# A graph-network kernel whose head is put in another order

## The chip, the cores and the metric

The kernel runs on the 8 cores of one Trainium2 chip, as one launch. Each core has TensorE (matmuls into PSUM), VectorE, ScalarE, GpSimd and SyncE (SP), which work through their own instruction lists and wait on each other by semaphores, and 16 DMA engines. The metric is device time in microseconds (us), of the slowest core; less is better.

## The reference

Inputs are x (8192 x 256), a dense 0/1 adjacency adj (8192 x 8192, float32), h0, a (512 x 1) and temp (5 numbers). Cut to what matters:

```python
h = maximum(layernorm(x), 0)
f1, f2 = h @ a[:256], h @ a[256:]
att = where(adj > 0, leaky_relu(f1 + f2.T, 0.2), -9e15)
U = softmax(att, axis=1); P = 0.5 * U
prop = U @ h; rowsum = sum(U * P, axis=1); xi = h * rowsum[:, None]
coe = sigmoid(temp)
feat = shrink(coe[2] * (prop - xi) + (1 - coe[2]) * (h + prop - xi), 1e-6)
pu = U @ feat
odd = coe[0] * (feat - coe[3] * pu) + (1 - coe[0]) * h0
even = pu + (feat - coe[3] * pu) * rowsum[:, None]
out = x + coe[1] * even + (1 - coe[1]) * odd
```

So there is a layer norm of every row, two dot products per row (f1 and f2), and then two products with the masked softmax matrix ("hops"), for which the whole adjacency is read.

## The kernel before

A core takes one half of the rows (4096) and a quarter of the 256 features (64). It needs h, f1 and f2 of all 8192 rows, so every core does the whole layer norm: 64 tiles of 128 rows, in 8 groups of 8 tiles (`XG`). This is the head. After it the adjacency comes as 256 halves of a chunk, 1 MB each, through 5 slots (`adjb`).

For a chunk, ScalarE makes an edge byte of each entry (`step_edge`, L407), VectorE compares a row of f1 with -f2 of each column tile (`compare`, L653; the row stands on all partitions, in `f1row`), joins both (`encode`, L659) and makes two fp8 masks (`masks`, L667 and L669), and TensorE multiplies masks with weights in `w1` (L801, L803). `w1` comes from h and exp(f2) in `value` and `rest` (VectorE) and `high` and `lower` (ScalarE). The last four blocks of rows add the second hop.

In the head, for a group g of tiles:

- SP loads x of the group into one of 4 slots (`load_x`, L300). A slot is free when TensorE's transposes, VectorE's dot products and GpSimd's copy of the group that was in it are done. The two halves of a, and temp, are loaded ahead of x.
- VectorE runs `norm_stats` (8 statistics L521, 8 aggregations L524, L527), ScalarE the square root (`deviations`, L394), VectorE the chain of six small operations on 8 columns (`norm_scales`, L539 to L544), each of which waits for the one before.
- ScalarE normalizes and rectifies 8 tiles in place (L416).
- GpSimd copies the core's own 64 features to `h_own` (L862) and adds them up over the groups (L865, L867).
- Of every four tiles, TensorE does the f1 and f2 of two (a pair: `transpose_pair` L745, ScalarE's `copy_ht` L400, `dot_pair` L755) and VectorE those of the other two (`dots`, L557, whose product goes to `junk`, in the f1 row slots).

VectorE's order is: scales of g, statistics of g + 1, dots of g - 1. `copy_ht` for the pairs of g - 1 stands between ScalarE's rectifiers of g. TensorE runs the dots of a pair four pairs behind its transposes.

Behind the eight groups the dots are gathered (L573), the maximum of f2 is taken over all rows with two small TensorE steps (L599 to L605, L766, L769), and ScalarE does the exponentials (L433 to L437). Before them it has the exponential for temp (L425), the first four edge halves (`step_edge(0)` and `(1)`) and the copy of the transposed f1 (L430), which SP writes to DRAM (L357) and reads back, spread over the partitions, for the first two row blocks (L313). SP issues four halves of the adjacency behind the last x, and the rest after the spreads, each when a slot is free (L305, L306). VectorE does `value(0)`, `rest(0)`, the mean of h (L641), `value(1)` and then the first compare.

## Time and profile before

| | us |
|---|---|
| median of 3 runs | 1099.39 |
| lowest and highest run | 1094.16 and 1099.68 |
| span of the profiled execution, slowest core (core 4) | 1102.9 |
| spans of the 8 cores | 1093.7 to 1102.9 |
| VectorE busy | 989.1 (90% of the span) |
| TensorE busy | 819.5 (74%) |
| ScalarE busy | 609.5 (55%) |
| GpSimd busy | 503.6 (46%) |
| DMA mean rate | 271 GB/s |

The profile shows one execution, on its slowest core, with times from the span's start. The shares are averages over stages of different kinds: the head (to about 108 us, with few adjacency transfers), the blocks of the first hop, the blocks that add the second hop, and a last part without adjacency. Busy time of different engines overlaps. Of the profiled execution itself the page gives the span alone, with no device time beside it.

### The profile page before, as it was taken

The page shows a single profiled execution, that of the slowest core. Times are in us where ns is not written, and L with a number is a line of the kernel's source. Part 1 is how long each engine was busy: PE and PEld are TensorE (multiplying, and loading weights), DVE is VectorE, ACT ScalarE, POOL GpSimd, SP SyncE. Part 2 cuts the span into 40 slices and gives each one's busy share as a digit, 9 for nine tenths or more (in the row PEclk, how much of TensorE's full clock was granted, in tenths as well). Part 3 has the DMA queues.
Part 4 walks back from the last instruction along what each step waited for, and adds up shares of the span by engine and source line. Part 5 has one row for each costly group of instructions (what it writes and reads, how often), then busy time and mean ns, then how long its engine had stood idle before and what let it go on. Part 6 is the DMA issues. An engine that isn't in the chain of part 4 may idle for free.

```text
span 1102.9 us, 31095 instructions; the slowest of 8 cores (1093.7 to 1102.9 us)
## 1 busy us (share of the span) xinstructions
PE 819.5 (74%) x12488; PEld 797.9 (72%) x12488; DVE 989.1 (90%) x1771; ACT 609.5 (55%) x467; POOL 503.6 (46%) x608
## 2 busy tenths in 40 slices
PE   1454576755875776586659787988898899999886
PEld 0454576655764776586659787988898899999786
DVE  4996999979987999898988999999999999994766
ACT  2558788756665666565655565555655556630001
POOL 0220000186028403810381756758584738585765
PEclk9999988997988798789879998999999899999999
DMA  6262999999999999999997999999998979951121
GB/s 162 81 225 60 326 336 337 322 318 338 335 337 325 323 335 313 337 331 328 313 326 240 313 346 309 324 296 335 291 334 269 336 240 341 324 189 40 40 92 55
DMA packets 50480, 298.54 MB, mean 271 GB/s; under 512 B 5856, under 2 KB 8992, under 8 KB 16544
## 3 DMA queue, kind: packets, MB, share of 16 engines
q1 hardware_dynamic: 50336, 296.54, 82.5%
q8 instruction: 99, 1.62, 0.6%
q14 instruction: 45, 0.37, 0.1%
HBM read 289.41 MB, written 7.11 MB: 269 GB/s over the span
## 4 chain that ended last, share of the span: by engine, by line
DMA 31%; DVE 31%; PE 16%; ACT 9%; issue 8%; POOL 3%; DVEq 0%; ACTq 0%; SPq 0%; POOLq 0%
DMA adjb<-adj 30%; DVE cmp L653 14%; ACT edge L407 6%; DVE code L659 6%; PE acc L781 4%; PE acc L783 4%; DVE m L669 4%; PE acc L803 3%; PE acc L801 3%; DVE f1row L557 2%; ACT w L416 2%; DVE sums L626 1%; DMA w<-x 1%; DVE sums L636 1%; PE acc L755 1%
## 5 line engine op out<-in xcount | busy, mean ns | idle before, releaser
L801 PE MATMUL acc<-w,m 128*128 128x132 f16 x4096 | 538.1, 229 | 209.8 <-DVE m L669 199.0
L407 ACT ACTIVATE edge<-adjb,small 128x2048 fp8e4<-128x2048 f32 x256 | 508.6, 2002 | 285.0 <-DMA adjb<-adj 256.2
L801 PEld LDWEIGHTS acc<-w,m 128*128 128x128 fp8e4 x4096 | 424.7, 104 | 226.3 <-issue 226.3
L803 PE MATMUL acc<-w,m 128*128 128x132 f16 x4096 | 538.5, 232 | 0.2 <-issue 0.2
L653 DVE TENSOR_SCALAR cmp<-f1row,nodes 128x512 uint8<-128x512 f32 (+1 forms) x768 | 472.9, 684 | 0.0
L803 PEld LDWEIGHTS acc<-w,m 128*128 128x128 fp8e4 x4096 | 414.2, 101 | 0.4 <-issue 0.4
L659 DVE TENSOR_TENSOR code<-edge,cmp 128x1024 uint32<-128x1024 uint32 x128 | 172.9, 1351 | 35.7 <-ACT edge L407 35.1
L888 POOL TENSOR_TENSOR sums<-sums,low 128x528 f32<-128x528 f32 (+1 forms) x12 | 26.9, 2238 | 323.3 <-ACT low L474 323.3
L781 PE MATMUL acc<-w,m 128*128 128x128 f16 x1360 | 156.6, 219 | 2.2 <-issue 2.2
L783 PE MATMUL acc<-w,m 128*128 128x128 f16 x1360 | 156.6, 219 | 0.0
L781 PEld LDWEIGHTS acc<-w,m 128*128 128x128 fp8e4 x1360 | 133.0, 98 | 2.4 <-issue 2.4
L783 PEld LDWEIGHTS acc<-w,m 128*128 128x128 fp8e4 x1360 | 132.9, 98 | 0.0
L667 DVE TENSOR_SCALAR m<-code 128x1024 uint32<-128x1024 uint32 x128 | 102.3, 799 | 3.3 <-PE acc L783 3.1
L669 DVE TENSOR_SCALAR m<-code 128x1024 uint32<-128x1024 uint32 x128 | 101.0, 789 | 0.0
L781 PE MATMUL acc<-w,um 128*128 128x128 f16 x688 | 79.9, 221 | 8.1 <-DVE um L696 5.9
L783 PE MATMUL acc<-w,um 128*128 128x128 f16 x688 | 79.9, 221 | 0.0
L781 PEld LDWEIGHTS acc<-w,um 128*128 128x128 fp8e4 x688 | 67.8, 99 | 10.2 <-issue 10.0
L694 DVE TENSOR_SCALAR um<-pk 128x256 uint32<-128x256 uint32 x86 | 40.0, 465 | 37.1 <-PE acc L783 33.4
L783 PEld LDWEIGHTS acc<-w,um 128*128 128x128 fp8e4 x688 | 67.9, 99 | 0.3 <-issue 0.3
L489 ACT ACTIVATE sums<-acc 128x512 f32<-128x512 f32 x16 | 9.6, 600 | 103.7 <-PE acc L783 63.8
L745 PE MATMUL acc<-ident,w 128*128 128x128 f32 x64 | 17.4, 428 | 53.0 <-ACT w L416 53.0
L897 POOL TENSOR_TENSOR nodes<-nodes,small 128x4 f32<-128x4 f32 (+1 forms) x12 | 9.9, 825 | 96.0 <-DVE small L684 96.0
(141 smaller groups left out, 810.5 us busy)
## 6 DMA issues: line engine op xcount, KB each, us to landing
adjb<-adj SPq DMA_DIRECT2D x256, 1024.0 KB, 14.0
w<-x SPq DMA_DIRECT2D x8, 1024.0 KB, 8.8
mask_scratch<-pk SPq DMA_DIRECT2D x23, 256.0 KB, 16.2
pk<-mask_scratch SPq DMA_DIRECT2D x23, 256.0 KB, 2.9
f1row<-f_scratch SPq DMA_DIRECT2D x4, 512.0 KB, 11.3
f1row<-f_scratch SPq DMA_DIRECT2D x8, 256.0 KB, 10.0
xh<-x_own SPq DMA_DIRECT2D x8, 128.0 KB, 9.0
xh<-h_own SPq DMA_DIRECT2D x8, 128.0 KB, 10.2
```

Source lines behind the costliest of these rows:

```text
L407: act.activation(edge[:, c % 2, i % 2 * (CH // 2):(i % 2 + 1) * (CH // 2)].bitcast(F8), adjb[:, i % ADJ_SLOTS, :], ACT.Sigmoid, bias=step_ ...
L416: act.activation(xs[:, g % X_SLOTS, i, :], xs[:, g % X_SLOTS, i, :], ACT.Relu, bias=nbias[:, t:t + 1], scale=rstd[:, t:t + 1]).then_inc(S[ ...
L653: dve.tensor_scalar(cmp[:, c % 2, k * rows:(k + 1) * rows], f1row[:, b % 2, 0:rows], thr[:, j:j + 1], CMP_BASE, ALU.is_gt, ALU.add).then_i ...
L659: dve.tensor_tensor(code[:, c % 2, :].bitcast(U32), edge[:, c % 2, :].bitcast(U32), cmp[:, c % 2, :].bitcast(U32), ALU.bitwise_and).then_i ...
L667: dve.tensor_scalar(m1[:, c % 2, :].bitcast(U32), src, M1_BITS, None, ALU.bitwise_and)\
L669: dve.tensor_scalar(m2[:, c % 2, :].bitcast(U32), src, M2_BITS, None, ALU.bitwise_and)\
L694: dve.tensor_scalar(um[:, d % 2, i, :].bitcast(U32), src, bits, None, ALU.bitwise_and)\
L781: pe.matmul(acc[:, bank, c0:c0 + 2 * FO], mask1, w2[:, j, 0, :], start=(first and t % 2 == 0), stop=False, skip_group_check=True)
L783: return pe.matmul(acc[:, bank, c0 + 2 * FO:c0 + 4 * FO], mask2, w2[:, j, 1, :], start=False, stop=(final and t % 2 == 1), skip_group_chec ...
L801: pe.matmul(acc[:, i, 0:2 * W], m1[:, c % 2, cs].bitcast(F8), w1[:, j, 0, :], start=first, stop=False, skip_group_check=True)
L803: last = pe.matmul(acc[:, i, 2 * W:4 * W], m2[:, c % 2, cs].bitcast(F8), w1[:, j, 1, :], start=False, stop=final, skip_group_check=True)
L888: then(pool.tensor_tensor(so, so, low[:, 0:it, :, :], ALU.add))
```

## The change

It re-orders the head and moves some of its work. x is loaded first, its first group in two halves, ahead of a and temp; the fifth adjacency half joins the four that are loaded ahead, and these five stand before the x of groups 4 to 7 in SP's order. The scale chain of a group is interleaved with statistics of the next. TensorE does 20 pairs instead of 16 (tiles 0, 4, 8, 12 and 14 of each 16, and the tile behind each) and VectorE the 24 other tiles. Row sums of `h_own` are a matmul with ones for each group, accumulated in PSUM, and no longer adds on GpSimd. TensorE runs dots three pairs behind the transposes. `junk` moves to another tile. The f1 of the first block's eight tiles is gathered, transposed, written and spread behind group 2, by which `load_x(5)` and later ones wait behind it on SP; the rest of f1 is copied out after the exponentials. Of the edge halves the first two stay ahead of the exponentials, the next two go behind `lower(0)`.

```diff
-DG = 4
-PAIRS = T // DG
+PAIR_TILES = [t for t in range(0, T, 2) if t % 4 == 0 or t % 16 == 14]
+PAIRS = len(PAIR_TILES)
+PE_TILES = sorted(PAIR_TILES + [t + 1 for t in PAIR_TILES])
+DOT_TILES = [t for t in range(T) if t not in PE_TILES]
-JUNK_SLOTS = 2 * IB // F
+JUNK_SLOTS = 8
+def pairs_to(t):
+    return sum(1 for t0 in PAIR_TILES if t0 < t)
+def dots_to(t):
+    return 2 * sum(1 for d in DOT_TILES if d < t)
...
         def _(sp):
-            sp.dma_start(acol[:, :, :], a).then_inc(S["a_in"], 16)
-            sp.dma_start(a_row, a_flat.partition_broadcast(P)).then_inc(S["a_in"], 16)
-            sp.dma_start(sig, temp.partition_broadcast(P)).then_inc(S["temp_in"], 16)
...
-            for g in range(X_SLOTS):
+            half_x = XG // 2
+            sp.dma_start(xs[:, 0, 0:half_x, :], x[:, 0:half_x, :]).then_inc(x_first, 16)
+            sp.dma_start(xs[:, 0, half_x:XG, :], x[:, half_x:XG, :]).then_inc(x_in[0], 16)
+            load_x(1)
+            sp.dma_start(acol[:, :, :], a).then_inc(S["a_in"], 16)
+            sp.dma_start(a_row, a_flat.partition_broadcast(P)).then_inc(S["a_row_in"], 16)
+            load_x(2)
+            load_x(3)
+            sp.dma_start(sig, temp.partition_broadcast(P)).then_inc(S["temp_in"], 16)
+            for i in range(ADJ_SLOTS):
+                load_half(i)
+            for g in range(X_SLOTS, NXG):
+                sp.wait_ge(S["tr_done"], pairs_to(XG * (g - X_SLOTS + 1)))
+                sp.wait_ge(S["vdots_done"], dots_to(XG * (g - X_SLOTS + 1)))
+                sp.wait_ge(S["own_done"], g - X_SLOTS + 1)
                 load_x(g)
-            for g in range(X_SLOTS, NXG):
-                sp.wait_ge(S["tr_done"], XG // DG * (g - X_SLOTS + 1))
-                sp.wait_ge(S["vdots_done"], XG * (g - X_SLOTS + 1))
-                sp.wait_ge(S["own_done"], 2 * (g - X_SLOTS) + 1)
-                load_x(g)
-            load_adj(0)
-            load_adj(1)
-            sp.wait_ge(S["f1_sb"], 1)
-            sp.dma_start(f1_dram, f1t).then_inc(S["f1_out"], 16)
-            sp.wait_ge(S["f1_out"], 16)
-            load_f1row(0)
+                if g == X_SLOTS:
+                    sp.wait_ge(S["f1_sb"], 1)
+                    sp.dma_start(f1_dram[0:IT], f1t[0:IT]).then_inc(S["f1_out"], 16)
+                    sp.wait_ge(S["f1_out"], 16)
+                    load_f1row(0)
+            sp.wait_ge(S["f1_sb"], 2)
+            sp.dma_start(f1_dram[IT:T], f1t[IT:T]).then_inc(S["f1_out"], 16)
+            sp.wait_ge(S["f1_out"], 32)
             load_f1row(1)
...
+            def copy_f1(n, rows):
+                act.wait_ge(S["f1_ps"], n)
+                if n == 2:
+                    act.wait_ge(S["f1_out"], 16)
+                act.activation(f1t[0:rows], acc[0:rows, 5, 0:P], ACT.Copy).then_inc(S["f1_sb"], 1)
...
-                    if i % 4 == 1 and g >= 1:
-                        copy_ht((t - XG) // DG)
+                    if i in (1, 3, 5) and ready:
+                        copy_ht(ready.pop(0))
...
+                if g == 2:
+                    copy_f1(1, IT)
+            for u in range(PAIRS):
+                if PAIR_TILES[u] // XG == NXG - 1:
+                    copy_ht(u)
+            act.wait_ge(S["const_done"], 5)
+            step_edge(0)
             act.wait_ge(S["temp_in"], 16)
             act.activation(sig, sig, ACT.Exp, scale=-1.0).then_inc(S["sig_e"], 1)
-            act.wait_ge(S["const_done"], 5)
-            step_edge(0)
-            step_edge(1)
-            act.wait_ge(S["f1_ps"], 1)
-            act.activation(f1t, acc[0:T, 5, 0:P], ACT.Copy).then_inc(S["f1_sb"], 1)
...
             act.activation(pp, pp, ACT.Exp).then_inc(S["exp_done"], 1)
+            copy_f1(2, T)
...
             lower(0)
+            step_edge(1)
             high(1)
...
-            norm_stats(0)
+            for i in range(XG):
+                norm_stat(0, i)
+            norm_means(0)
             for g in range(NXG):
-                norm_scales(g)
+                for i in range(6):
+                    norm_scale(g, i)
+                    if g + 1 < NXG and i > 0:
+                        norm_stat(g + 1, i - 1)
                 if g + 1 < NXG:
-                    norm_stats(g + 1)
+                    for i in range(5, XG):
+                        norm_stat(g + 1, i)
+                    norm_means(g + 1)
                 if g == 1:
-                    dve.wait_ge(S["a_in"], 32)
+                    dve.wait_ge(S["a_row_in"], 16)
                 if g >= 1:
-                    dots(g - 1)
-            dots(NXG - 1)
+                    for t in DOT_TILES:
+                        if t // XG == g - 1:
+                            dots(t)
+                if g == 2:
+                    dve.wait_ge(S["dots_done"], 2)
+                    dve.tensor_copy(f12_4[:, 0:2], f_first).then_inc(S["f_first"], 1)
+                    dve.wait_ge(S["vdots_done"], dots_to(XG))
+                    dve.wait_ge(S["f_first"], 1)
+                    dve.tensor_scalar(thr[:, 0:XG], f2[:, 0:XG], -1.0, None, ALU.mult).then_inc(S["f_first"], 1)
...
+            def sum_rows(g):
+                pe.wait_ge(S["own_done"], g + 1)
+                last = pe.matmul(acc[:, 4, :], ones[:, :], h_own[:, g * XG:(g + 1) * XG, :].rearrange("p t f -> p (t f)"),
+                                 start=(g == 0), stop=(g == NXG - 1))
...
+            def dots_and_sum(u):
+                dot_pair(u)
+                if u > 0 and PAIR_TILES[u] // XG != PAIR_TILES[u - 1] // XG:
+                    sum_rows(PAIR_TILES[u - 1] // XG)
             for u in range(PAIRS):
-                if u >= HT_SLOTS:
-                    dot_pair(u - HT_SLOTS)
+                if u >= 3:
+                    dots_and_sum(u - 3)
+                if u == 6:
+                    pe.wait_ge(S["f_first"], 2)
+                    pe.transpose(acc[0:IT, 5, 0:P], f1[:, 0:IT], ident[:, :]).then_inc(S["f1_ps"], 1)
                 transpose_pair(u)
-            for u in range(PAIRS - HT_SLOTS, PAIRS):
-                dot_pair(u)
+            for u in range(PAIRS - 3, PAIRS):
+                dots_and_sum(u)
...
-            pe.wait_ge(S["own_done"], 2 * NXG)
-            pe.matmul(acc[:, 4, :], ones[:, :], t1[:, :, :].rearrange("p t f -> p (t f)"), start=True, stop=True)\
-                .then_inc(S["h_sum"], 1)
-            pe.wait_ge(S["f1_sb"], 1)
+            sum_rows(NXG - 1)
+            pe.wait_ge(S["f1_sb"], 2)
...
-                hg = h_own[:, g * XG:(g + 1) * XG, :]
-                pool.tensor_copy(hg, xs[:, g % X_SLOTS, :, 0:FO]).then_inc(S["own_done"], 1)
-                pool.wait_ge(S["own_done"], 2 * g + 1)
-                if g == 0:
-                    pool.tensor_copy(t1[:, :, :], hg).then_inc(S["own_done"], 1)
-                else:
-                    pool.tensor_tensor(t1[:, :, :], t1[:, :, :], hg, ALU.add).then_inc(S["own_done"], 1)
+                pool.tensor_copy(h_own[:, g * XG:(g + 1) * XG, :], xs[:, g % X_SLOTS, :, 0:FO]).then_inc(S["own_done"], 1)
```

`norm_stat`, `norm_means` and `norm_scale` are the former `norm_stats` and `norm_scales` cut into single steps; the first statistics of group 0 wait for the first half of x alone. `sum_rows` raises `h_sum` in its last call.

## Rows read from the trace of the kernel before

**Rows 1.** view of stretches: busy us (x instructions) per engine, PEclk, DMA share, GB/s
```profile
160.00:180.00 20.00, 12.86 (x190) 12.40 (x188) 20.00 (x37) 16.06 (x13) 0.00 (x0) 0.91 1.00 336
280.00:400.00 120.00, 83.76 (x1224) 80.79 (x1225) 110.64 (x136) 76.38 (x42) 41.12 (x36) 0.89 1.00 332
```

**Rows 2.** timeline of VectorE in the head: start us, us, engine, line, operation
```profile
12.17 2.71 DVE L521 BATCH_NORM_STATS2 low<-w 128x6 f32<-128x256 f32 x8 [10.83 <-DMA w<-x]
...
17.59 0.20 DVE L539 RECIPROCAL nodes<-nodes 128x8 f32<-128x8 f32 x1 [1.69 <-ACT nodes L394]
...
33.38 0.19 DVE L539 RECIPROCAL nodes<-nodes 128x8 f32<-128x8 f32 x1
...
34.88 2.71 DVE L521 BATCH_NORM_STATS2 low<-w 128x6 f32<-128x256 f32 x8
...
38.61 0.43 DVE L557 SCALAR_TENSOR_TENSOR f1row<-w,t 128x256 f32<-128x256 f32 x1
...
41.10 1.48 DVE L557 SCALAR_TENSOR_TENSOR f1row<-w,t 128x256 f32<-128x256 f32 x1
...
42.86 0.19 DVE L539 RECIPROCAL nodes<-nodes 128x8 f32<-128x8 f32 x1
```

**Rows 3.** timeline of GpSimd, the third group's row sums
```profile
41.03 1.26 POOL L867 TENSOR_TENSOR t<-t,h_own 128x512 f32<-128x512 f32 x1
```

**Rows 4.** timeline of ScalarE, the rectifiers of one group and the next root
```profile
35.03 1.09 ACT L416 ACTIVATE w<-w,nodes 128x256 f32<-128x256 f32 x2 [4.38 <-DVE nodes L544]
...
39.45 0.20 ACT L394 ACTIVATE nodes<-low 128x8 f32<-128x8 f32 x1
```

**Rows 5.** timeline of TensorE in the head, one pair and the end
```profile
37.25 1.71 PE L755 MATMUL acc<-acol,code 128*128 128x2 f32 x8
38.82 1.09 PE L745 MATMUL acc<-ident,w 128*128 128x128 f32 x4
39.71 1.71 PE L755 MATMUL acc<-acol,code 128*128 128x2 f32 x8
...
87.43 6.83 PE L755 MATMUL acc<-acol,code 128*128 128x2 f32 x32
...
96.51 2.08 PE L773 MATMUL acc<-t,ones 128*128 128x512 f32 x2
```

**Rows 6.** timeline of ScalarE at the handover
```profile
91.55 7.68 ACT L407 ACTIVATE edge<-adjb,small 128x2048 fp8e4<-128x2048 f32 x4
...
99.41 1.28 ACT L433 ACT_TABLE_LOAD   x1
100.70 0.35 ACT L433 ACTIVATE nodes<-nodes,small 128x64 f32<-128x64 f32 x1
```

**Rows 7.** timeline of VectorE at the handover
```profile
96.95 0.15 DVE L605 TENSOR_SCALAR small<-small 128x1 f32<-128x1 f32 x1
...
107.59 2.74 DVE L653 TENSOR_SCALAR cmp<-f1row,nodes 128x1024 uint8<-128x1024 f32 x4
```

**Rows 8.** timeline of SP's queue, start us and us of issue
```profile
99.47 0.50 SPq L357 DMA_DIRECT2D f_scratch<-low  x1
...
102.19 2.65 SPq L306 DMA_DIRECT2D adjb<-adj  x3
```

**Rows 9.** view of the DMA in five stretches: moved, or issues to landing
```profile
DMA packets 652, 1.94 MB, mean 162 GB/s; under 512 B 320, under 2 KB 320, under 8 KB 448
...
w<-x SPq DMA_DIRECT2D x1, 1024.0 KB, 5.6
...
w<-x SPq DMA_DIRECT2D x1, 1024.0 KB, 8.0
...
DMA packets 454, 3.24 MB, mean 324 GB/s; under 512 B 58, under 2 KB 58, under 8 KB 58
...
f1row<-f_scratch SPq DMA_DIRECT2D x2, 512.0 KB, 6.9
```

**Rows 10.** view of stretches, one behind the head's end
```profile
116.00:120.00 4.00, 4.00 (x39) 4.00 (x38) 4.00 (x7) 3.72 (x4) 0.00 (x0) 1.00 0.98 338
```

More of the change, by code:

```diff
@@ L413, in _ @@
                 act.wait_ge(S["nb_done"], g + 1)
+                ready = [u for u in range(PAIRS) if PAIR_TILES[u] // XG == g - 1]
                 for i in range(XG):
@@ L516, in _, with norm_stat, norm_means @@
             dve.memset(step_bias, STEP_BIAS).then_inc(S["const_done"], 1)
-            def norm_stats(g):
-                dve.wait_ge(x_in[g % X_SLOTS], 16 * (g // X_SLOTS + 1))
-                for i in range(XG):
-                    dve.bn_stats(stats[:, g * XG + i, :], xs[:, g % X_SLOTS, i, :]).then_inc(S["stats_done"], 1)
+            def norm_stat(g, i):
+                if g == 0 and i == 0:
+                    dve.wait_ge(x_first, 16)
+                elif i == 0 or (g == 0 and i == XG // 2):
+                    dve.wait_ge(x_in[g % X_SLOTS], 16 * (g // X_SLOTS + 1))
+                dve.bn_stats(stats[:, g * XG + i, :], xs[:, g % X_SLOTS, i, :]).then_inc(S["stats_done"], 1)
+            def norm_means(g):
                 dve.wait_ge(S["stats_done"], XG * (g + 1))
@@ L527, in norm_stats, with norm_scale @@
                 dve.tensor_scalar(ve[:, ts], mv[:, ts, 1], EPS, None, ALU.add).then_inc(S["ve_done"], 1)
[L529 removed]
+            def norm_scale(g, i):
                 ts = slice(g * XG, (g + 1) * XG)
                 chain = S["rstd_chain"]
[L534 to L545 removed]
@@ L561, in _ @@
-            norm_stats(0)
+                if i == 0:
+                    dve.wait_ge(S["sd_done"], g + 1)
+                    dve.reciprocal(rstd[:, ts], rstd[:, ts]).then_inc(chain, 1)
+                    return
+                dve.wait_ge(chain, 5 * g + i)
+                if i == 1:
+                    dve.tensor_tensor(ytmp[:, ts], rstd[:, ts], rstd[:, ts], ALU.mult).then_inc(chain, 1)
+                elif i == 2:
+                    dve.tensor_tensor(ytmp[:, ts], ytmp[:, ts], ve[:, ts], ALU.mult).then_inc(chain, 1)
+                elif i == 3:
+                    dve.tensor_scalar(ytmp[:, ts], ytmp[:, ts], -0.5, 1.5, ALU.mult, ALU.add).then_inc(chain, 1)
+                elif i == 4:
+                    dve.tensor_tensor(rstd[:, ts], rstd[:, ts], ytmp[:, ts], ALU.mult).then_inc(chain, 1)
+                else:
+                    dve.scalar_tensor_tensor(nbias[:, ts], mv[:, ts, 0], -1.0, rstd[:, ts], ALU.mult, ALU.mult)\
+                        .then_inc(S["nb_done"], 1)
@@ new lines, in dots @@
+            def dots(t):
+                g = t // XG
+                dve.wait_ge(S["relu_done"], t + 1)
+                for k, f in enumerate((f1, f2)):
+                    n = 2 * DOT_TILES.index(t) + k
+                    if n >= JUNK_SLOTS:
+                        dve.wait_ge(S["vdots_done"], n - JUNK_SLOTS + 1)
+                    dve.scalar_tensor_tensor(junk[:, n % JUNK_SLOTS, :], xs[:, g % X_SLOTS, t % XG, :], 1.0,
+                                             a_row[:, k * F:(k + 1) * F], ALU.mult, ALU.mult,
+                                             accum_out=f[:, t:t + 1]).then_inc(S["vdots_done"], 1)
@@ L571, in _ @@
+            for t in DOT_TILES:
+                if t // XG == NXG - 1:
+                    dots(t)
             dve.wait_ge(S["dots_done"], PAIRS)
-            for k, f in enumerate((f1, f2)):
-                dve.tensor_copy(f.rearrange("p (u t) -> p u t", t=DG)[:, :, 0:2], f_ps[:, :, :, k]).then_inc(S["f_sb"], 1)
-            dve.wait_ge(S["vdots_done"], 2 * T // DG * 2)
+            dve.tensor_copy(f12_4[:, 2:], f_ps[:, 2:]).then_inc(S["f_sb"], 1)
+            dve.tensor_copy(f12_16, f_more).then_inc(S["f_sb"], 1)
@@ L576, in coefficients @@
+            dve.wait_ge(S["vdots_done"], dots_to(T))
             def coefficients():
@@ L749, in dot_pair @@
             def dot_pair(u):
+                t = PAIR_TILES[u]
+                to = f_first[:, t // 4] if t < XG else f_ps[:, t // 4] if t % 4 == 0 else f_more[:, t // 16]
                 pe.wait_ge(S["ht_done"], u + 1)
```

61 lines of the change are left out of this document (24 added, 37 removed).

## Prediction

> **What bounds the kernel now.** I read the view of stretches first, to see where which engine is full. Behind the head VectorE is busy all of 160 to 180 us and the DMA engines' share is 1.00; from 280 to 400 us the DMA share is still 1.00 and VectorE has some 8% to spare [rows 1]. So once the first chunks run, the adjacency stream is served back to back. Nothing can shorten it: it can only start sooner. The head, to about 108 us, moves little, so what the change is worth is how much sooner VectorE's first compare and the stream's restart come.
>
> Then the timelines of the head. VectorE sets the pace there: a group takes 9.48 us from reciprocal to reciprocal (33.38 to 42.86) [rows 2]. Of these 5.23 are scale chain and statistics (33.38 to 38.61) and 4.25 are eight dot products, which at 0.345 each would be 2.76. One of them lasts 1.48 us instead of 0.42 [rows 2], just when GpSimd runs its row-sum add of 1.26 us [rows 3]; another 0.4 goes the same way to GpSimd's copy. ScalarE starts its rectifiers 1.65 us after the reciprocal and is at the next square root 4.42 us later [rows 4], so it has slack. TensorE needs 1.57 us for a pair's dot products and 0.88 for its transposes (start to start), and ends at 94.26, after four queued pairs [rows 5].
>
> Last, the handover. ngmax is ready at 97.10, 2.84 after TensorE's end, but ScalarE does four edge activations (1.92 each), a copy and a table load (1.28) before the exponential at 100.70 [rows 6]. The first compare follows at 107.59; ngmax and the compare are [rows 7]. The f1 write is issued at 99.47 and the first further half of the stream at 102.19 [rows 8].
>
> **Start of the head.** x moves ahead of the three small loads, its first eighth in halves. Its full landing is the start of the first four remaining statistics: no sooner than a lone load's 5.6 us after an issue near 1.5, so 7.1 [rows 9], and no later than the present 12.1 [rows 2]. I take 8.0, nearer a lone load, since less than half of the four loads is ahead of it. From the first statistics to the reciprocal are 5.42 us now [rows 2]; four statistics (0.34 each) are past by then, so the first reciprocal is at 8.0 + 4.1 = 12.1 instead of 17.59.
>
> **A group's step.** Interleaved, the five small operations wait for no one: 0.28 to the first, then four times 0.10 + 0.34, so the bias is 2.04 after the reciprocal and the rectifiers start at 2.3 instead of 1.65. The chain hides in the statistics, but ScalarE starts 0.65 later. The dots begin at 2.04 + 0.1 + 4 x 0.34 + 1.0 = 4.5 instead of 5.23. VectorE's step is then 4.5 + 2.76 + 0.4 = 7.7 behind an even group (four tiles) and 5.9 to 6.3 behind an odd one (two). ScalarE's loop is rectifier start 2.3, seven rectifiers of 0.5 and two or three copies of 0.46, and 0.3 for root and hop: 7.0 or 7.5, and 0.4 where GpSimd's copy now meets the chain. So I take 7.7 for odd and 7.9 for even steps; the first, without dots, is 6.1. Reciprocals: 12.1, 18.2, 25.9, 33.8. The row-sum adds leave GpSimd, which takes the 1.06 us off VectorE; that is in the 7.7.
>
> **Two late loads.** Group 4's x needs group 0's slot, free at 25.9, but five halves of the adjacency (5.24 MB) are now queued ahead of it. By 12.0 us 1.94 MB had moved; of the 10.75 MB up to the end of this load 8.8 are left, at 324 GB/s 27 us, so it lands about 39.2 [rows 9]. It is needed at 34.2: a stall of 5 us in which the rectifiers of group 3 wait too, as its bias is now behind a statistic of group 4. The Trainium skill, page "DMA: Bandwidth & Descriptors", section Queues, rings and completion order, says that an engine's descriptors of one issuing queue are consumed in ring order, which speaks against these halves. The trace agrees in part: a load of x with halves issued behind it took 8.0 us against 5.6 alone [rows 9], so later transfers do mix in; in strict order it lands at the 39.2 above, alone it would be 31.5 and there would be no stall.
>
> Group 5's x is held longer. SP stands at the first block's f1 in between. TensorE reaches that transpose only after dot pairs 2 and 3, a row sum and a transposed pair: rectifiers of group 2 from 28.6, copy at 30.1, then 1.57 + 1.75 + 0.88 + 1.57 + 0.4 = 36.3; the copy ends near 36.6. Write and issue take 2.72 with two spreads' issues [rows 8] and queue behind group 4's x, so group 5's x is issued at about 40 and lands 5.6 + 1.6 (0.52 MB of f1 rows ahead of it) later, at 47.2. Bounds: 5.6, or 6.9 and 8.0 in turn [rows 9], so 45.6 to 54.9; I take 47.2, as no halves follow it. The rectifiers of group 4 start 1.9 later, at 49.2. Even with group 4's x in time this load would come within a microsecond of that. The loads of groups 6 and 7 are issued a step of 7.7 to 7.9 ahead and take 5.6: hidden, and if they took over 8.2 each would stall.
>
> **TensorE becomes the head's bound.** There are 20 pairs instead of 16, and a row sum per group of two 512-column matmuls: 2.08 us with their tail [rows 5], 1.75 start to start (bounds 1.7 and 2.08). Two groups want 5 x 2.45 + 2 x 1.75 = 15.75 us of TensorE in steps of 15.6, so after the stall it never catches up. Dot pair 7 can start when its copy ends, 49.2 + 1.5 = 50.7. From there 13 dot pairs, five row sums and ten transposed pairs lie in a row: 20.4 + 8.75 + 8.8 = 38.0, end 88.7, against 94.26: 5.6 sooner. The last rectifiers are ahead of that: reciprocals 54.4 (49.2 + 4.42 + 0.46 + 0.3), 62.1 and 70.0, so rectifiers from 71.7 to 76.8, and VectorE's last dots end soon after. The row sums cost nothing before only if TensorE had idle time; here two of them are among the last pairs, 3.5 us in the open.
>
> **Handover.** ngmax 2.84 later, exponential at 91.6. ScalarE is free by then: the last transposes end three dot pairs and a row sum (6.5) before 88.7, their copy by 83.0; table 1.28, two edges 3.84, table and sigmoid's exponential 1.5, so 89.6. That is 9.1 sooner than 100.70: 5.6 from TensorE's end and 3.5 because two edge activations and a table load leave the path. The compare goes to 98.5; its f1 rows have long landed. The second pair of edges now stands behind the first low parts (to about 102) and is done before VectorE's second encode, some 4 us later: hidden, else its lateness is paid one for one. SP's f1 write waits for the exponentials (0.9) and the copy: stream restart at 95.2, 7.0 sooner. The fifth half and 0.52 MB of f1 rows are already in, 1.57 MB at 336 GB/s [rows 1], 4.7 us. The stream thus gains 11.7, VectorE 9.1. VectorE's full first block can hold the stream back by some of the 2.6 between; its spare 8% later gives it back [rows 1]. I take 11.0. The other edits (junk in another tile, waits renamed, two copies of other shape, the f1 of eight columns) are counted at 0 to 0.5 us; VectorE's shorter steps behind odd groups hide them, and without that cover they cost what they last.
>
> **Sum.** The profiled span is 1102.9, so 1091.9 for the same execution; that span is 3.5 above the median run (1099.39). From the median: 1088.4.
>
> **Rivals.**
> (1) TensorE's clock rises in the head. Now it does not: from 116 to 120 us matmuls take 0.103 us each, the 1.2 GHz level, though the granted column shows 1.00 [rows 10]; from 160 to 180 they take 0.068, the 2.4 GHz level [rows 1]. In the head a row sum's 512 columns take as long as the 1.2 GHz level would, and the four gapless pairs of two-column dots up to 94 kept their pace [rows 5]. With row sums between, the engine streams more. The Trainium skill, page "TensorE: Matmul & The Clock Gate", section Part 1: The HAM clock gate, says that sustained activity releases the throttle; the rise behind 116 agrees, and in the head no run shows it yet. Then transposes and sums take half, ScalarE bounds: rectifiers to 76.8, three copies to 78.2, edges and tables to 84.8, exponential 15.9 sooner, the stream 18.5: about 1082.
> (2) The loads of x cost more than I sum: f1 rows and x in turn put group 5's x at up to 54.9, 7.7 later, less what TensorE's queue takes up; gain 3 to 8, about 1094. For it: the 8.0 row.
> (3) The head's gain does not reach the end: VectorE or the stream absorbs it and under 2.5 us are left, about 1098. Against it: the DMA share of 1.00.
> (4) Slower: a load now has one step and 0.4 us (8.2) where it had 9.48 + 1.5. If the loads of groups 5 to 7 land in over about 12 us each, three stalls of 3.7 use up the gain; at 13.5 they cost 16 and the time is 1104. No row of a lone load is near it.
>
> **Chances.** Forecast (1085 to 1092) 0.50, clock 0.17, dearer loads 0.18, absorbed 0.09, slower 0.06. A difference under 0.5% (5.5 us) cannot be told from none in this kernel. Faster: 0.50 + 0.17 + 0.10 of the dearer loads = 0.77; within: the rest of these and the absorbed case, 0.17; slower: 0.06. The range takes the bounds of the loads, the row sums and the clock: 1080 to 1095.5.
>
> **What would show it.** In the profile after: the first statistics near 6 to 8 us; no long dot beside GpSimd; VectorE waiting for x at group 4 near 34 to 39 and group 5 near 45 to 47; TensorE without gaps from about 51 to 89; exponential near 91.6 without a table load just ahead of it; first compare near 98.5; the first restarted half issued near 95. TensorE's transposes at 0.44 instead of 0.88 would bring rival 1. I am wrong if the waits for x are missing or each over 5 us, or if the compare comes sooner and the stream doesn't.

## The result and the profile after

The changed kernel took 1085.64 us (median of 4 runs, 1085.14 to 1087.3) against 1097.74 for the kernel before (4 runs, 1094.16 to 1099.68): ratio 0.9886, 95% interval 0.9859 to 0.9913. By the ratio that is 12.5 us less (interval 9.5 to 15.5; the two medians differ by 12.1), where 11.0 were forecast. The profile after is of core 7, with a span of 1083.8; the eight cores' spans are 1071.5 to 1083.8.

VectorE's timeline in the head after the change (start us, us, engine, line, operation, and in brackets the idle time before it and what ended it):

```profile
5.03 1.41 DVE L562 BATCH_NORM_STATS2 low<-w 128x6 f32<-128x256 f32 x4 [3.69 <-DMA w<-x]
7.21 1.41 DVE L562 BATCH_NORM_STATS2 low<-w 128x6 f32<-128x256 f32 x4 [0.78 <-DMA w<-x]
...
11.34 0.20 DVE L578 RECIPROCAL nodes<-nodes 128x8 f32<-128x8 f32 x1 [1.69 <-ACT nodes L423]
...
24.78 0.20 DVE L578 RECIPROCAL nodes<-nodes 128x8 f32<-128x8 f32 x1
...
32.51 0.20 DVE L578 RECIPROCAL nodes<-nodes 128x8 f32<-128x8 f32 x1 [1.11 <-ACT nodes L423]
...
36.82 0.43 DVE L562 BATCH_NORM_STATS2 low<-w 128x6 f32<-128x256 f32 x1 [3.83 <-DMA w<-x]
...
43.30 0.42 DVE L601 SCALAR_TENSOR_TENSOR um<-w,t 128x256 f32<-128x256 f32 x1
...
45.49 0.43 DVE L562 BATCH_NORM_STATS2 low<-w 128x6 f32<-128x256 f32 x1 [1.02 <-DMA w<-x]
...
87.17 0.26 DVE L633 COPY nodes<-acc 128x56 f32<-128x56 f32 x1 [13.27 <-PE acc L819]
...
96.86 2.73 DVE L714 TENSOR_SCALAR cmp<-f1row,nodes 128x1024 uint8<-128x1024 f32 x4
```

Against [rows 2] the first statistics start at 5.03 and the second half's at 7.21 instead of 12.17, the first reciprocal is at 11.34 instead of 17.59, and a group takes 7.73 (24.78 to 32.51) instead of 9.48. The long dot of 1.48 is gone: dots last 0.42. VectorE waits for x twice, 3.83 and 1.02. The first compare is at 96.86 instead of 107.59 [rows 7], and ahead of the gathering of the dots VectorE idles 13.27 behind TensorE.

TensorE's timeline:

```profile
50.70 2.06 PE L826 MATMUL acc<-h_own,ones 128*128 128x512 f32 x2
52.55 1.06 PE L807 MATMUL acc<-ident,w 128*128 128x128 f32 x4
53.40 1.21 PE L819 MATMUL acc<-acol,code 128*128 128x2 f32 x8
54.47 0.63 PE L807 MATMUL acc<-ident,w 128*128 128x128 f32 x4
54.94 0.95 PE L819 MATMUL acc<-acol,code 128*128 128x2 f32 x8
...
64.22 1.84 PE L819 MATMUL acc<-acol,code 128*128 128x2 f32 x8 [2.18 <-ACT code L429]
...
81.81 2.05 PE L826 MATMUL acc<-h_own,ones 128*128 128x512 f32 x2
83.66 3.41 PE L819 MATMUL acc<-acol,code 128*128 128x2 f32 x16
```

Here are the dots' end, 87.07 instead of 94.26 [rows 5], and a thing that no row of before has: behind a row sum some transposed pairs take 0.63 instead of 1.09, and the dots 0.95 instead of 1.71. That is the 2.4 GHz level. From 64.22 on nothing is idle for 22.85 us, and the pace is the 1.2 GHz level again; the granted clock there reads 0.50. On each of the other seven cores a pair behind 76 us took 0.63, and their dots end between 80.0 and 84.9.

ScalarE at the handover, on core 7:

```profile
82.51 3.90 ACT L443 ACTIVATE edge<-adjb,small 128x2048 fp8e4<-128x2048 f32 x2
86.43 1.28 ACT L467 ACT_TABLE_LOAD   x1
87.72 0.21 ACT L467 ACTIVATE small<-small 128x5 f32<-128x5 f32 x1
90.03 0.35 ACT L470 ACTIVATE nodes<-nodes,small 128x64 f32<-128x64 f32 x1 [2.10 <-DVE small L666]
```

The exponential is at 90.03 instead of 100.70 [rows 6], and on this core ScalarE has idled 2.10 for ngmax: no edge and no table load stands just ahead of it. On the other seven cores it is the other way round. VectorE and ScalarE of core 0:

```profile
79.35 3.90 ACT L443 ACTIVATE edge<-adjb,small 128x2048 fp8e4<-128x2048 f32 x2
...
83.13 0.15 DVE L666 TENSOR_SCALAR small<-small 128x1 f32<-128x1 f32 x1
...
83.27 1.28 ACT L467 ACT_TABLE_LOAD   x1
84.56 0.21 ACT L467 ACTIVATE small<-small 128x5 f32<-128x5 f32 x1
84.67 0.33 ACT L470 ACTIVATE nodes<-nodes,small 128x64 f32<-128x64 f32 x1
```

Here ngmax is ready at 83.28, and the exponential follows ScalarE's own edges, table load and exponential for temp without a wait. It comes 3.95 behind the end of the dots on these seven cores, 2.96 on core 7.

SP's transfers:

```profile
25.00 0.33 SPq L314 DMA_DIRECT2D w<-x  x1
...
37.75 13.70 SPq L314 DMA_DIRECT2D w<-x  x3
91.42 0.33 SPq L387 DMA_DIRECT2D f_scratch<-low  x1
...
93.33 16.45 SPq L319 DMA_DIRECT2D adjb<-adj  x7
```

The second write of f1 is at 91.42 where the write of before was at 99.47, and the stream starts again at 93.33 instead of 102.19 [rows 8].

Last the view of stretches (columns as in [rows 1]):

```profile
0.00:12.00 12.00, 0.00 (x0) 0.00 (x0) 4.35 (x22) 1.49 (x2) 1.15 (x7) 1.00 0.79 215
12.00:25.00 13.00, 5.83 (x26) 5.07 (x26) 11.06 (x61) 9.25 (x20) 0.62 (x2) 1.00 1.00 344
25.00:36.80 11.80, 10.22 (x45) 8.71 (x43) 6.38 (x34) 5.84 (x13) 1.22 (x2) 1.00 0.92 315
...
80.00:93.30 13.30, 10.21 (x35) 7.16 (x33) 4.18 (x21) 9.28 (x13) 0.00 (x0) 0.50 0.01 3
...
160.00:180.00 20.00, 12.85 (x216) 12.40 (x214) 20.00 (x37) 15.77 (x13) 0.00 (x0) 1.00 1.00 341
280.00:400.00 120.00, 82.81 (x1294) 79.66 (x1292) 113.68 (x141) 77.49 (x42) 42.75 (x36) 0.93 1.00 334
```

Behind the head nothing has changed in kind against [rows 1]: DMA share 1.00, VectorE full at first and 5% free later.

### The profile page after: what moved, and what is told of

Same layout as the page of the kernel before. It is cut to its first block, busy times and chain, and to the rows that moved or that the text cites. A ratio compares the mean times of both kernels' runs of the same rounds, so it can differ in the third digit from the quotient of the medians.

```text
span 1083.8 us, 31194 instructions; the slowest of 8 cores (1071.5 to 1083.8 us)
## 1 busy us (share of the span) xinstructions
PE 838.8 (77%) x12551; PEld 809.0 (75%) x12551; DVE 972.8 (90%) x1741; ACT 609.5 (56%) x471; POOL 503.1 (46%) x600
## 4 chain that ended last, share of the span: by engine, by line
DVE 35%; DMA 27%; PE 14%; issue 10%; ACT 7%; POOL 4%; SPq 1%; DVEq 0%; POOLq 0%; ACTq 0%
DMA adjb<-adj 25%; DVE cmp L714 18%; DVE code L720 7%; ACT edge L443 5%; DVE m L730 5%; PE acc L860 3%; PE acc L862 3%; PE acc L882 2%; PE acc L880 2%; DMA w<-x 2%; PE acc L819 1%; ACT w L453 1%; DVE sums L697 1%; DVE sums L687 1%; PE acc L826 1%
## 5 line engine op out<-in xcount | busy, mean ns | idle before, releaser
L714 DVE TENSOR_SCALAR cmp<-f1row,nodes 128x512 uint8<-128x512 f32 (+1 forms) x768 | 477.8, 688 | 0.0
L720 DVE TENSOR_TENSOR code<-edge,cmp 128x1024 uint32<-128x1024 uint32 x128 | 168.4, 1316 | 19.5 <-ACT edge L443 18.9
L961 POOL TENSOR_TENSOR sums<-sums,low 128x528 f32<-128x528 f32 (+1 forms) x12 | 33.2, 2770 | 312.0 <-ACT low L513 311.6
L453 ACT ACTIVATE w<-w,nodes 128x256 f32<-128x256 f32 x64 | 34.7, 593 | 19.5 <-DVE nodes L590 19.5
```

The costliest lines, as they stand in the source:

```text
L453: act.activation(xs[:, g % X_SLOTS, i, :], xs[:, g % X_SLOTS, i, :], ACT.Relu, bias=nbias[:, t:t + 1], scale=rstd[:, t:t + 1]).then_inc(S[ ...
L714: dve.tensor_scalar(cmp[:, c % 2, k * rows:(k + 1) * rows], f1row[:, b % 2, 0:rows], thr[:, j:j + 1], CMP_BASE, ALU.is_gt, ALU.add).then_i ...
L720: dve.tensor_tensor(code[:, c % 2, :].bitcast(U32), edge[:, c % 2, :].bitcast(U32), cmp[:, c % 2, :].bitcast(U32), ALU.bitwise_and).then_i ...
L961: then(pool.tensor_tensor(so, so, low[:, 0:it, :, :], ALU.add))
```

## The experiments

All are edits of the changed kernel, but for the last two, which are edits of the kernel before. Milestones are start times in us, each the mean over the eight cores of one profiled execution (the cores of one differ by up to 9 us, so means are compared and not single cores, and a difference of 1 or 2 us between two means says little by itself); "dots" is the end of TensorE's last dots, "stream" the issue of the first half of the adjacency behind the exponentials. Ratios are to the kernel before on the same chip.

| kernel | dots | exponential | compare | stream | ratio (95% interval) |
|---|---|---|---|---|---|
| before | 93.7 | 100.1 | 107.1 | 101.6 | 1 |
| changed | 83.7 | 87.5 | 94.3 | 90.5 | 0.9886 (0.9859 to 0.9913) |
| f1 behind x | 85.5 | 89.0 | 95.8 | 92.1 | 0.9862 (0.9835 to 0.9890) |
| halves behind x | 88.3 | 91.7 | 98.5 | 94.9 | 0.9893 (0.9861 to 0.9924) |
| both behind x | 79.4 | 83.1 | 89.9 | 86.1 | 0.9833 (0.9802 to 0.9865) |
| three row sums last | 85.3 | 88.2 | 95.5 | 91.5 | 0.9861 (0.9832 to 0.9890) |
| 16 pairs | 83.5 | 86.5 | 93.3 | 89.7 | 0.9879 (0.9856 to 0.9903) |
| row sums on GpSimd | 86.8 | 89.8 | 96.6 | 93.1 | 0.9871 (0.9851 to 0.9892) |
| all four late, 16 pairs | 76.2 | 79.1 | 86.2 | 82.4 | 0.9790 (0.9764 to 0.9817) |
| all late, 20 pairs | 79.3 | 82.3 | 89.3 | 85.6 | 0.9824 (0.9806 to 0.9841) |
| all late, 16 pairs, chain in one piece | 81.3 | 84.2 | 91.3 | 87.5 | 0.9872 (0.9855 to 0.9889) |
| stream late | 85.6 | 89.0 | 95.9 | 100.7 | 0.9937 (0.9914 to 0.9960) |
| before, two edges later | 93.2 | 97.4 | 104.2 | 97.8 | 0.9978 (0.9963 to 0.9994) |
| before, x first | 89.2 | 95.7 | 102.6 | 97.2 | 0.9980 (0.9961 to 0.9998) |

### The two late loads

In three kernels the first block's f1, the five halves, or both go behind all loads of x on SP.

```diff
             for g in range(X_SLOTS, NXG):
...
-                if g == X_SLOTS:
-                    sp.wait_ge(S["f1_sb"], 1)
-                    sp.dma_start(f1_dram[0:IT], f1t[0:IT]).then_inc(S["f1_out"], 16)
-                    sp.wait_ge(S["f1_out"], 16)
-                    load_f1row(0)
+            sp.wait_ge(S["f1_sb"], 1)
+            sp.dma_start(f1_dram[0:IT], f1t[0:IT]).then_inc(S["f1_out"], 16)
+            sp.wait_ge(S["f1_out"], 16)
+            load_f1row(0)
```

> The changed kernel, but SP's write and spread of the first block's f1 stand behind the last load of x. Theory: the wait for group 5's x (1.0 us on the profiled core) goes, that for group 4's (3.8) stays, and TensorE's queue starts at most 1 us sooner: 1084.6 to 1085.6. Rival, that the f1 spread is what holds the head: 3 to 5 us faster.

```diff
             sp.dma_start(sig, temp.partition_broadcast(P)).then_inc(S["temp_in"], 16)
-            for i in range(ADJ_SLOTS):
-                load_half(i)
             for g in range(X_SLOTS, NXG):
...
+            for i in range(ADJ_SLOTS):
+                load_half(i)
             sp.wait_ge(S["f1_sb"], 2)
```

> The changed kernel, but the five adjacency halves are issued behind the last load of x. Theory: the wait for group 4's x (3.8 us on the profiled core) goes, but group 5's x still stands behind the first block's f1, whose transpose TensorE reaches near 35, and now waits 3 to 5 us, so the two waits are in parallel and the time falls by 1 us at most: 1084.6 to 1085.6. Rival, that each wait costs for itself: 3.8 us faster, 1082.

Neither edit alone brought the dots' end forward. VectorE's timeline with the f1 behind x (core 7) has one wait for x, for group 4:

```profile
38.98 0.43 DVE L561 BATCH_NORM_STATS2 low<-w 128x6 f32<-128x256 f32 x1 [5.16 <-DMA w<-x]
```

With the halves behind x (core 6) it also has one, now for group 5:

```profile
46.65 0.43 DVE L562 BATCH_NORM_STATS2 low<-w 128x6 f32<-128x256 f32 x1 [5.42 <-DMA w<-x]
```

The total of these waits, 5.4 us a core in the changed kernel, stayed at 5.1 and 6.9. In the changed kernel group 4's wait is 4.5 of it as a mean, group 5's 0.8: the first puts group 5's statistics off to about the time at which group 5's x lands. So with the f1 moved little could be gained, and with the halves moved the wait taken away at group 4 was paid at group 5, whose x still stands behind f1.

The two edits together:

> The changed kernel with both: the f1 spread and the five halves behind the last load of x. Theory: no wait for x after group 3, group steps of 7.5 us right through, TensorE without gaps from about 29 us; at the 1.2 GHz level its dots end near 79.5 (87.1 on the profiled core now), over the cores 3 to 7 us sooner, and the time falls by about 5 us to 1080. Rival, that TensorE's queue hides the waits anyway: under 1 us, as one wait alone.

With both moved there is no wait for x on any core, the last rectifiers end at 70.6 instead of 75.8, the dots at 79.4 instead of 83.7, and the time falls to 0.9833 (the interval overlaps the changed kernel's by a hair, 0.9859 to 0.9865). So the two stalls cover each other: for each edit alone the ratio cannot be told from the changed kernel's, and both together are worth 4.3 us at the dots' end.

### TensorE's queue: row sums and pairs

```diff
-                if u > 0 and PAIR_TILES[u] // XG != PAIR_TILES[u - 1] // XG:
+                if u > 0 and PAIR_TILES[u] // XG != PAIR_TILES[u - 1] // XG and PAIR_TILES[u - 1] // XG < 5:
                     sum_rows(PAIR_TILES[u - 1] // XG)
...
-            sum_rows(NXG - 1)
+            for g in range(5, NXG):
+                sum_rows(g)
```

> The changed kernel, but the row sums of groups 5 and 6 are done behind the last dot pair, with that of group 7. If TensorE's queue sets the end of the head (theory), two sums of 1.75 us at the 1.2 GHz level leave it: TensorE's dots end 2 to 3.5 us sooner on every core, the exponential 2 to 3, and the time falls by about 2.5 us to 1083. If TensorE only trails VectorE or ScalarE (rival), the dots end where they did and the time stays at 1085.6 within 1.

The dots did not end sooner (85.3 against 83.7), though two row sums of 1.85 had left the queue ahead of them. A difference is in the transposed pairs: 13 of 160 on the eight cores ran at 0.63, against 30 in the changed kernel. But with the f1 or the halves moved, where TensorE's order is the changed kernel's, it was 16 of 160 each, so this number varies without the sums' place. What the place alone does these runs do not show.

```diff
-PAIR_TILES = [t for t in range(0, T, 2) if t % 4 == 0 or t % 16 == 14]
+PAIR_TILES = list(range(0, T, 4))
...
```

> The changed kernel, but with 16 pairs on TensorE again (tiles 0 and 1 of every four) and 32 tiles on VectorE, all else as changed. If TensorE's queue sets the end of the head (theory), four pairs of 2.45 us leave it and it no longer trails: its dots end 3.7 us behind the last rectifier, near 79.5 (83.7 on average over the cores now), ScalarE's edges and tables then set the exponential near 83.5 (87.5 now), and the time falls by about 4 us to 1081.5. If VectorE sets the head (rival), 16 dots more at 0.345 us make it up to 5 us slower, to 1090.

Also missed: 83.5. With the stalls left in, the rectifiers end as late as in the changed kernel (75.7), and behind them still stand the last transposes, three dot pairs and a row sum.

Then the sums went back to GpSimd, with one matmul at the end, as before:

```diff
                 dot_pair(u)
-                if u > 0 and PAIR_TILES[u] // XG != PAIR_TILES[u - 1] // XG:
-                    sum_rows(PAIR_TILES[u - 1] // XG)
...
+                if g == 0:
+                    pool.tensor_copy(t1[:, :, :], hg).then_inc(S["t_sum"], 1)
+                else:
+                    pool.tensor_tensor(t1[:, :, :], t1[:, :, :], hg, ALU.add).then_inc(S["t_sum"], 1)
```

> The changed kernel, but the row sums are GpSimd's adds again and one matmul at the end. Theory: TensorE loses seven sums of 1.75 us and no longer sets the pace, but the add now runs beside VectorE's scale chain, each group's step grows by 0.4 to 1.2 us, the last rectifier by 2 to 4, and the dots end where they do now, within 1.5 us of 83.7: 1084 to 1087. If taking the adds off GpSimd was what gained (rival), the dots end 5 to 7 us later and the time is about 1091.

Here no transposed pair of the 160 ran at 0.63, and the dots ended 3.1 later than in the changed kernel (86.8 against 83.7), between what the two sides expected. But the last rectifiers end 3.3 later too (79.1 against 75.8), so the later rectifiers account for it as well as TensorE's clock would. GpSimd's timeline on core 6 has the add:

```profile
55.90 1.27 POOL L940 TENSOR_TENSOR t<-t,h_own 128x512 f32<-128x512 f32 x1 [0.21 <-POOL h_own L933]
```

and VectorE's has, at the same time, one step of the chain on 8 columns:

```profile
55.97 1.22 DVE L586 TENSOR_SCALAR low<-low 128x8 f32<-128x8 f32 x1
```

Elsewhere this step lasts 0.15. So the cost which the adds had on a dot in [rows 2, 3] is still there, and moves to whatever small step meets it. The time (0.9871) cannot be told from the changed kernel's.

### Everything late

Both moves on SP, three sums last, 16 pairs, and the copy of the first f1 one group later:

```diff
...
-                if g == 2:
+                if g == 3:
                     copy_f1(1, IT)
...
```

> The changed kernel with all of these: f1 spread and five halves behind the last x, 16 pairs, the row sums of groups 5 to 7 behind the last dots, and ScalarE's copy of the first f1 one group later. Theory: group steps of 7.6 us without a wait for x, last rectifier near 70, dots end near 74, ScalarE's edges and tables set the exponential near 78 (83.1 on average with the first two parts alone), and the time is about 1075. Rival, that what is left of the head's gain no longer reaches the end: 1080 as with the first two alone.

The dots end at 76.2 and the time is 1078.67 us, ratio 0.9790: 23 us less than before, and the lowest ratio of all kernels here. The dots end 2.2 later than expected, and the interval overlaps that of both loads moved alone (0.9802 to 0.9865), so the time does not decide between theory and rival. TensorE now waits for ScalarE between the last pairs (core 3):

```profile
67.56 1.09 PE L805 MATMUL acc<-ident,w 128*128 128x128 f32 x4 [0.19 <-ACT w L452]
68.44 1.71 PE L817 MATMUL acc<-acol,code 128*128 128x2 f32 x8
70.49 1.09 PE L805 MATMUL acc<-ident,w 128*128 128x128 f32 x4 [0.34 <-ACT w L452]
```

The same with 20 pairs:

```diff
-PAIR_TILES = list(range(0, T, 4))
+PAIR_TILES = [t for t in range(0, T, 2) if t % 4 == 0 or t % 16 == 14]
...
```

> The variant with everything late and 16 pairs, but with 20 pairs as in the changed kernel. Theory (the 3.2 us by which the dots ended sooner there than with both loads moved alone, 76.2 against 79.4, were the two row sums in TensorE's last queue): dots' end 76 to 77, time within 1.5 of the 16-pair variant. Rival (they were the four extra pairs): dots' end 79 to 79.8, time 1.5 to 3 above it.

The dots end at 79.3, so for them the rival holds: the 3.1 us come with the four extra pairs, and not with the two row sums. But the eight cores differ, and that says when the pairs cost something. On cores 0, 5 and 7 no pair ran at 0.63 and the dots ended at 81.0 to 82.0; on the other five 3 to 6 of 20 pairs did, and the dots ended at 77.5 to 79.0. Core 5, TensorE:

```profile
75.02 1.09 PE L806 MATMUL acc<-ident,w 128*128 128x128 f32 x4
75.90 5.12 PE L818 MATMUL acc<-acol,code 128*128 128x2 f32 x24
```

and core 4:

```profile
64.03 0.63 PE L806 MATMUL acc<-ident,w 128*128 128x128 f32 x4
64.50 0.95 PE L818 MATMUL acc<-acol,code 128*128 128x2 f32 x8
66.16 0.63 PE L806 MATMUL acc<-ident,w 128*128 128x128 f32 x4 [0.71 <-ACT w L452]
```

Core 5 is not idle from 29.8 us to the end of its dots at 81.0; core 4 at the higher level has caught up and waits for ScalarE. In time the 16-pair and 20-pair kernels (1078.67 and 1077.99 us, on two chips; the intervals overlap) are not told apart.

Last, the scale chain in one piece again:

```diff
                 for i in range(6):
                     norm_scale(g, i)
-                    if g + 1 < NXG and i > 0:
-                        norm_stat(g + 1, i - 1)
                 if g + 1 < NXG:
-                    for i in range(5, XG):
+                    for i in range(XG):
                         norm_stat(g + 1, i)
```

> The variant with everything late and 16 pairs, with the six steps of the scale chain in one piece ahead of the next group's statistics again, each waiting for the one before. Theory (VectorE paces the head, so the chain between the statistics is worth 0.73 us a group): reciprocals 8.2 apart instead of 7.5, the last one 5 later, rectifiers 0.65 sooner behind it, so dots' end 4 to 4.5 later (80.5), compare 90.5, time 4 higher. Rival (ScalarE paces it at 7.5 and starts 0.65 sooner with the chain in one piece): reciprocals 7.5 to 7.7 apart, dots' end within 1, time unchanged within 1.

VectorE's reciprocals on core 1:

```profile
53.39 0.19 DVE L577 RECIPROCAL nodes<-nodes 128x8 f32<-128x8 f32 x1
...
61.80 0.19 DVE L577 RECIPROCAL nodes<-nodes 128x8 f32<-128x8 f32 x1
```

and with the chain interleaved, on core 3:

```profile
49.06 0.20 DVE L577 RECIPROCAL nodes<-nodes 128x8 f32<-128x8 f32 x1
56.63 0.20 DVE L577 RECIPROCAL nodes<-nodes 128x8 f32<-128x8 f32 x1
```

A group takes 8.41 instead of 7.57, the dots end 5.1 later, and the ratio rises from 0.9790 to 0.9872. The theory holds: VectorE paces the head once the stalls are gone, and the interleaving is worth 0.84 a group. The rise of 0.0082 is 9 us, more than the 4 expected and the 5.1 by which the compare is later; the two ran on different chips, and what the rest is was not found.

### Which start sets the end

```diff
             load_f1row(1)
+            sp.wait_ge(S["hi_done"], 4)
             stored = r_in = 0
```

> The changed kernel, but SP restarts the adjacency stream only when ScalarE has done both high parts of the second group, 8 to 9 us later than now (90.5 on average over the cores); VectorE's first compare and the first edges stay. If the start of the stream sets the end (theory of the forecast, 11.7 of stream against 9.1 of VectorE), all of it comes back: 1094. If VectorE's start sets it and the stream has the slack that the change gave it (rival, 15.8 against 12.7 on average, so 3), 5 to 6 us: 1091. If neither, under 2 us.

The stream started at 100.7, 10.2 later than in the changed kernel, and VectorE's compare at 95.9, 1.6 later. The ratio rose by 0.0051, 5.6 us (the two intervals just part, at 0.9913 and 0.9914): more than the compare's lateness, about half of the stream's. VectorE's waits from 90 to 300 us show how much of the lateness it felt. On core 7 with the stream late (us in total, times, longest):

```profile
DVE code L721 <- ACT edge L444: 4.4, 4, 1.4
```

and in the changed kernel:

```profile
DVE code L720 <- ACT edge L443: 0.8, 1, 0.8
```

As a mean over the cores these waits for edges are 5.5 against 1.0 (1.2 to 1.5 in the three other kernels that ran on its chip). So 8.6 us by which the stream is later than the compare turn into 4.5 us of waiting, and 1.6 + 4.5 = 6.1 agrees with the 5.6 measured. By this reading the stream had some 4 us to spare in the changed kernel, and VectorE's start set the end. The time alone would not show it: from the two intervals I estimate 2 to 9.5 us for the difference. That VectorE's start carries through to the end the traces of other kernels bear out: with both loads moved the first encode is 4.4 us sooner than in the changed kernel and the last of the 128 also 4.4; with the halves alone moved they are 4.2 and 5.5 later (means over the cores).

### Two parts of the change alone

In the kernel before, `step_edge(1)` goes behind `lower(0)`:

```diff
             step_edge(0)
-            step_edge(1)
...
             lower(0)
+            step_edge(1)
             high(1)
```

> The kernel before with one edit: two of the four edge activations go behind the first low parts. Theory (ScalarE's four edges hold up the exponential in the kernel before): means over the cores were dots' end 93.7, exponential 100.1, compare 107.1; without two edges (3.84) ScalarE is free about 3.8 sooner, but ngmax, 2.84 after the dots' end, then sets the start near 97; exponential 97 to 97.5, compare 104 to 104.5, time 2.6 to 3.1 lower. Rival (the exponential is sooner, but the second edges then stand in front of the second encode, and VectorE pays it back): exponential 97, compare near 104.5, time unchanged within 0.8.

ScalarE on core 7:

```profile
97.22 1.28 ACT L432 ACT_TABLE_LOAD   x1 [1.11 <-DVE small L605]
98.51 0.35 ACT L432 ACTIVATE nodes<-nodes,small 128x64 f32<-128x64 f32 x1
```

ScalarE now idles 1.11 for ngmax, but a table load is still between. The exponential comes 2.7 sooner, the compare 2.9, and the time is 0.0022 less (2.4 us, interval 0.7 to 4.1). The theory holds.

And x ahead of the three small loads:

```diff
-            sp.dma_start(acol[:, :, :], a).then_inc(S["a_in"], 16)
-            sp.dma_start(a_row, a_flat.partition_broadcast(P)).then_inc(S["a_in"], 16)
-            sp.dma_start(sig, temp.partition_broadcast(P)).then_inc(S["temp_in"], 16)
...
             for g in range(X_SLOTS):
                 load_x(g)
+            sp.dma_start(acol[:, :, :], a).then_inc(S["a_in"], 16)
+            sp.dma_start(a_row, a_flat.partition_broadcast(P)).then_inc(S["a_in"], 16)
+            sp.dma_start(sig, temp.partition_broadcast(P)).then_inc(S["temp_in"], 16)
```

> The kernel before with one edit: a and temp are loaded behind the first four loads of x. Theory (the start of the head moves everything in it): first full statistics at 7.2 to 8.5 instead of 12.2, so dots' end near 89.5 instead of 93.7, exponential near 96, compare near 103, time 4 lower (about 0.4%). Rival (the start is absorbed, as a then lands late for TensorE and for VectorE's first dots): statistics early, but dots' end no more than 1 sooner and the time unchanged.

VectorE on core 4:

```profile
7.59 2.71 DVE L520 BATCH_NORM_STATS2 low<-w 128x6 f32<-128x256 f32 x8 [6.26 <-DMA w<-x]
```

The dots end 4.5 sooner, as does the compare. The time is 0.0020 less, 2.2 us (interval 0.2 to 4.3): the start is not absorbed in the head, but the compare's 4.5 lies just outside the interval, so part of it may not reach the end. If these two parts add, they are 7.4 of the 12.8 us by which the compare came sooner; the rest, the shorter steps less the two stalls, was not run on the kernel before.

## Why the prediction was right, and which steps were not

The forecast of 1088.4 took 11.0 off a median of 1099.39; off the 1097.74 of the four runs it would be 1086.7, and 1085.64 was measured. Sign and size hold, but the sum is made of steps that missed in opposite directions.

**Start of the head.** First reciprocal 12.1 forecast, 11.34 measured on core 7 and 11.07 to 12.97 on the eight cores. The x of the second half landed ahead of the 8.0 that I took, at 7.2.

**A group's step.** 7.7 and 7.9 forecast; 7.48 and 7.73 measured (17.30 to 24.78, 24.78 to 32.51). The interleaving, which I put at 0.73, measured 0.84. Dots no longer meet the adds; GpSimd's copy meets the first chain step, as forecast: 0.54 at 25.08 and 0.53 at 43.94, where it is 0.17 alone.

**Two late loads.** Both waits came, 3.83 and 1.02 (forecast 5, and rectifiers of group 4 at 49.2; they were at 47.28). Group 4's x landed at 36.8 instead of 39.2, and the term that was off is the start of the sum: by 12 us not 1.94 MB but 215 GB/s x 12 = 2.58 MB had moved, and then 344 and 315 GB/s. Together that is 10.77 MB by 36.8, where 10.75 were queued up to the end of this load. So it landed just when all bytes ahead of it had (the fifth half was in at 34.1). The Trainium skill, page "DMA: Bandwidth & Descriptors", section Queues, rings and completion order, says that an engine's descriptors of a queue are consumed in ring order; the trace agrees with that to 0.02 MB, and the mixing that I read out of the 8.0 row is not needed here. As forecast, the second load comes no sooner when the first is in time: group 5's statistics start at 46.65 on core 6 with the halves moved, at 45.49 on core 7 of the changed kernel. That is why moving the halves alone gained nothing and both together gave 4.3 at the dots' end.

**TensorE becomes the head's bound.** Right in kind, wrong in size: forecast 38.0 us without a gap and an end at 88.7, 5.6 sooner than before; measured 22.85 us without a gap on core 7, and an end 10.0 sooner as a mean of the cores (83.7, between 80.0 and 87.1). On core 7, whose last stretch kept the lower level, the end is 1.6 ahead of the forecast; the other seven had part of their last pairs at the higher one. In the place of the step came rival 1 in part: on all cores 30 of 160 transposed pairs ran at the 2.4 GHz level, none in the kernel before and none with the sums on GpSimd, so in these runs the rise came only with row sums among the pairs. It did not come wherever they stood: the last 22.85 us of core 7 have three of them and kept the lower level. So the rival's 1082 was not reached either.

**Handover.** Forecast 3.5 off the way from the dots' end to the exponential; measured 2.6 (6.4 before, 3.8 after, means), and 2.2 of it by moving two edges alone (93.2 to 97.4). That ScalarE is free before ngmax held on core 7 alone. From the last copy to the exponential it needs 6.6, as forecast (78.04 to 84.67 on core 0), but the forecast had 5.7 from that copy to the end of the dots, and core 0 took 2.7 (to 80.73), with a granted clock of 1.00. So on seven of eight cores ScalarE's chain set the exponential, 1.0 behind what ngmax allowed; rival 1 had that bound.

**Sum.** This is the step that failed. I had the stream ahead by 11.7 and VectorE by 9.1, and took 11.0, nearer to the stream's gain. Both lay otherwise: VectorE's compare gained 12.8 as a mean and the stream's restart 11.1 with 4.7 prefetched, and the waits in the kernel with the stream delayed speak for VectorE's start as the one that set the end; the stream's 15.8 lies just outside the interval of the gain (9.5 to 15.5). The gain of 12.5 is the compare's 12.8. That the 11.0 came close is two misses that cancelled: too little for TensorE, and the wrong start of two.

**Rivals.** Dearer loads (2) fell: the waits for x came to 5.4 us a core, where this rival needed some 6 more than the forecast's 7. The absorbed gain (3) fell for the changed kernel, and in the four kernels with the stalls gone (compare 17.2, 20.9, 17.8 and 15.8 sooner, time 18.4, 23.1, 19.3 and 14.0 less). For the first part alone, x first, it stays open whether all of the 4.5 arrived. Slower (4) did not come.

**Open.** What decides on which core and in which pair TensorE's clock rises was not found: with all late and 20 pairs, it rose in the head on five cores and not on the other three. And the cost of the two row sums in TensorE's last queue was not separated from the clock.

## What to carry to other kernels

Where two transfers are late in a row, take out both before judging either. When two engines each could set the end of a stage, add up what each waits for the other behind it: delaying one of them shows which has slack. Count TensorE's time in a stage at both levels of its clock, since which one it gets can differ by core: in the changed kernel the dots ended at 80.0 on core 5 and at 87.1 on core 7, with the last rectifiers only 1.2 apart. And read the end of a stage on several cores: on core 7 ScalarE waited for ngmax, on the seven others ngmax was ready first.

## What the runs showed of the hardware

Being without a gap did not bring TensorE to the 2.4 GHz level: the last 22.85 us on core 7 went by at 1.09 for a transposed pair, while pairs with idle time near them, at 54.47 and 56.27, took 0.63; with all late and 20 pairs core 5 was without a gap for 51 us, five row sums among them, at 1.09. With row sums set between the pairs some rose, and without them none of 128 in the kernel before, nor of 160 with the sums on GpSimd. A row sum at the higher level takes 1.10 instead of 2.06 (core 0 of the changed kernel, at 64.62). In the stretches of the head the granted column reads 1.00 up to 52 us, while the pairs in them take 1.09: the durations tell the level there, not the column. From 64.2 to 87.1 column and durations agree, at 0.50.

An add of GpSimd over 128x512 holds up not only a VectorE operation with two tensors, but also a step with one: 8 columns took 1.22 instead of 0.15. The Trainium skill, page "SBUF — State Buffer", section Who interferes with whom, says that GpSimd and VectorE share a pair of ports as an exclusive lock, also for a one-input operation in a mode that uses both ports. The trace agrees with the blocking, for as long as the rest of the add's 1.27; that the step on 8 columns runs in such a mode no run shows.
